# Attention: the third bfloat16 part of keys and queries, written by ScalarE in place of GpSimd

## The chip, the core and the metric

The kernel runs on one core of one Trainium2 chip. The metric is the device time of one execution in microseconds (us), the median of several; lower is better. The engines are TensorE (PE, its weight loads PEld), VectorE (DVE), ScalarE (ACT), GpSimd (POOL) and SyncE (SP), which here only issues transfers.

## What is computed

The reference is a decoder block on 16 sequences of 256 tokens of width 256: a state-space stage, cross-attention and a mixture of experts, each with a residual and a layer norm. The change lies in the attention:

```python
q = _apply_rope(q)
k = _apply_rope(k)
Q = split_heads(q @ Wq_w.T + Wq_b)
K = split_heads(k @ Wk_w.T + Wk_b)
V = split_heads(v @ Wv_w.T + Wv_b)
scores = jnp.einsum('bhqd,bhkd->bhqk', Q, K) / jnp.sqrt(jnp.float32(D_K))
attn = jax.nn.softmax(scores, axis=-1)
out = jnp.einsum('bhqk,bhkd->bhqd', attn, V)
```

There are 16 heads of depth 16 (`B, NH, D, L = 16, 16, 256, 256`), and the queries' source is `x`, the keys' and values' is the context.

## The kernel before

**Parts.** Scores are made with bfloat16 matmuls at a float32's precision. Each float32 query and key is written as three bfloat16 parts (`PARTS = 3`): the value rounded, the rest rounded, the rest of that. The matmul's depth holds six pairs of parts (`Q_ORDER`, `K_ORDER`), 16 rows each, and three rows more for the parts of the row maximum. ScalarE's `take_k(b)` and `take_q(b)` read the projected sequence from PSUM, add the bias and write the first part and the float32 (`kb`, `QT`). GpSimd's `split` makes the rest in four instructions on 128x512 elements: subtract the first part (L1533), cast to the second (L1534), subtract it (L1535), cast to the third (L1536). `link` makes GpSimd wait for its own last instruction. The fourth raises `k_split` or `q_split`.

**Transfers.** SP saves the parts to HBM (`save_k`, `save_q`, L1431), and reads them back as rows of the matmul's depth (`stack_q`, `stack_k`, L1439): six transfers of 64 KB for each half of the heads (`c` = 0 for heads 0 to 7, 1 for 8 to 15) and each of q and k. `move_max` (L1445) adds the three rows of maxima, `load_v` (L1451) the values, `load_ctx` (L1427) a later context. SP works these off in program order, and each step begins with its waits:

```python
for b in range(0, ROUNDS.stop):
    if b >= 1 and real(b + 1):
        stack_q(b + 1, 1)
        stack_k(b + 1, 1)
    if b >= 1 and real(b):
        move_max(b, 1)
...
    if real(b + 3):
        save_k(b + 3)
    if real(b + 1):
        move_max(b + 1, 0)
    if real(b + 3):
        save_q(b + 3)
```

Left out there are `load_v(b + 1)`, then `stack_q` and `stack_k` of `(b + 2, 0)`, ahead of `save_k`, and `load_ctx(b + CTX)` at the end of a pass.

**Rounds.** The attention runs in rounds of 16 heads, one sequence a round, and the engines keep to the same written order. In round `b` TensorE makes at each head the scores of sequence `b + 1` (L2081, for the row maxima, `ps_s`) and the transposed scores of sequence `b` (L2092, with the maxima in the matmul, `ps_t`). At head 8 both need the second half's rows (`c` = 1): the scores wait for the stacks, the transposed scores for the moved maxima too. Between heads it projects k at head 3 and q at head 5 (L2046), weighs the values (L2105), and turns the parts of the maxima (`turn_max`, L2069). DVE takes the row maxima (L1763), GpSimd splits them into parts (`split_max`, L1553 to L1557) and scatters routed rows (L1563). ScalarE takes the exponential of each head's transposed scores (`exps`, L1606), `take_k(b + 3)` at head 4 (L1656), `take_q(b + 3)` at head 6 (L1615), and copies the turned maxima (`take_max`, L1624) at heads 3 and 11. GpSimd's order in a round is `split_max(b, 1)`, six scatters, `split_k(b + 3)`, `split_max(b + 1, 0)`, `split_q(b + 3)`, `k_rope(b + 4)`.

Semaphores tie these together; every engine works off its own list in order.

Of the kernel before, what the change touches and what calls it, by code (L numbers as in the profile page):

```python
# [7 lines left out]
ALU = mybir.AluOpType  # L8
ACT = mybir.ActivationFunctionType
# [26 lines left out]
PARTS = 3  # L36
# [1263 lines left out]
def attention_phase(nc, dram, X, ident, front, ffn, signals, table, slots_dram):  # L1300
# [3 lines left out]
    with ExitStack() as ctx:  # L1304
        def sb(name, shape, dt=F32):
            return ctx.enter_context(nc.sbuf_tensor(name, shape, dt))
# [14 lines left out]
        QT, kb = sb("QT", [P, DC, L]), sb("kb", [P, DC, L])  # L1321
        q_parts, k_parts = sb("q_parts", [P, DC, PARTS, L], BF16), sb("k_parts", [P, DC, PARTS, L], BF16)
# [35 lines left out]
        k_saved, q_saved, pool_chain = front.k_saved, front.q_saved, front.chain  # L1358
        kr_made, k_split, q_split = front.kr_made, front.k_split, front.q_split
# [27 lines left out]
        def routed(b, step):  # L1387
            return b * SLOTS + step

        def real(b):  # L1390
            return 0 <= b < B
# [4 lines left out]
        def mask_at(b):  # L1396
            return b * 2 + 2

        COUNTS = ps_m[1][:, 0, 0:48].rearrange("p (i e) -> p i e", e=16)[:, :, 0:NE]
        ROUNDS = range(-1, B + 4)  # L1400
        SCALES = 6
# [109 lines left out]
        @block.gpsimd  # L1511
        def _(g):
            links = [front.LINKS]

            def link(ins):
                links[0] += 1
                ins.then_inc(pool_chain, 1)
                g.wait_ge(pool_chain, links[0])

            def k_rope(b):  # L1520
                g.wait_ge(ctx_in[b % CTX], 16 * (b // CTX + (b % CTX >= AHEAD)))
                if b >= 1:
                    g.wait_ge(p_k, b)
                nc.gpsimd.tensor_tensor(krope_a[:, :, :], ctxT[b % CTX][:, :, :], cos[:, :, :], ALU.mult)
                for c in range(DC):
                    last = nc.gpsimd.tensor_tensor(krope_b[:, c, :], ctxT[b % CTX][:, 1 - c, :], sin[:, c, :],
                                                   ALU.mult)
                link(last)
                nc.gpsimd.tensor_tensor(krope_a[:, :, :], krope_a[:, :, :], krope_b[:, :, :],
                                        ALU.add).then_inc(kr_made, 1)  # L1530

            def split(value, parts, done):
                link(nc.gpsimd.tensor_tensor(value, value, parts[0], ALU.subtract))  # L1533
                link(nc.gpsimd.tensor_copy(parts[1], value))  # L1534
                link(nc.gpsimd.tensor_tensor(value, value, parts[1], ALU.subtract))  # L1535
                nc.gpsimd.tensor_copy(parts[2], value).then_inc(done, 1)  # L1536

            def split_k(b):
                g.wait_ge(kb_made, b + 1)
                split(kb[:, :, :], [k_parts[:, :, a, :] for a in range(PARTS)], k_split)  # L1540

            def split_q(b):
                g.wait_ge(q_made, b + 1)
                split(QT[:, :, :], [q_parts[:, :, a, :] for a in range(PARTS)], q_split)

            def split_max(b, c):
                n = b * DC + c
                g.wait_ge(h_max, b * NH + (c + 1) * HC)
                if n >= 1:
                    g.wait_ge(p_n, n)  # L1550
                value = neg_max[:, b % 2, :, c * HC:(c + 1) * HC]
                parts = [n_parts[:, :, a, :] for a in range(PARTS)]
                link(nc.gpsimd.tensor_copy(parts[0], value))  # L1553
                link(nc.gpsimd.tensor_tensor(n_rest[:, :, :], value, parts[0], ALU.subtract))
                link(nc.gpsimd.tensor_copy(parts[1], n_rest[:, :, :]))
                link(nc.gpsimd.tensor_tensor(n_rest[:, :, :], n_rest[:, :, :], parts[1], ALU.subtract))
                nc.gpsimd.tensor_copy(parts[2], n_rest[:, :, :]).then_inc(n_split, 1)  # L1557

            def scatter(b, j):
                if j == 0:  # L1560
                    g.wait_ge(route_step, routed(b, SLOTS))
                for t in range(b * TT, (b + 1) * TT):
                    g.indirect_dma_start(  # L1563
                        out=slots_dram, out_offset=bass.IndirectOffsetOnAxis(ap=slot_of[:, j, t:t + 1], axis=0),
                        in_=X[:, t, :], in_offset=None).then_inc(sent, 16)

            for q in range(2):
                nc.gpsimd.memset(V[q][:, DK * NH:VS * NH], 1.0)
                nc.gpsimd.memset(V[q][:, (VS + DK) * NH:], 1.0).then_inc(pads_set, 1)
            k_rope(2)  # L1570
            split_max(0, 0)
            split_max(0, 1)
            split_k(2)
            k_rope(3)
            split_max(1, 0)
            for b in range(0, ROUNDS.stop):
                if b == B - 1:
                    g.wait_ge(sent, 16 * TT * TOPK * (b - 4))
                if real(b) and b >= 1:
                    split_max(b, 1)  # L1580
                if real(b - 4):
                    for j in range(TOPK):
                        scatter(b - 4, j)
                if real(b + 3):
                    split_k(b + 3)
                if b >= 1 and real(b + 1):
                    split_max(b + 1, 0)
                if real(b + 3):
                    split_q(b + 3)
                if real(b + 4):  # L1590
                    k_rope(b + 4)
                if b == 2:
                    g.wait_ge(route_in, 16 * len(route_loads))
                    nc.gpsimd.tensor_copy(tri_bf[:, :], tri[:, :]).then_inc(route_in, 1)
            g.wait_ge(sent, 16 * NT * TOPK)

        @block.scalar
        def _(act):
# [9 lines left out]
            def take_q(b):  # L1608
                act.wait_ge(p_q, b + 1)
                if b >= 1:  # L1610
                    act.wait_ge(q_split, b)
                    act.wait_ge(q_saved, 16 * b)
                for c in range(DC):
                    for to in (q_parts[:, c, 0, :], QT[:, c, :]):
                        last = nc.scalar.activation(to, ps_m[1][:, c, :], ACT.Identity,  # L1615
                                                    bias=bq[:, c:c + 1], scale=SCALE)
                last.then_inc(q_made, 1)

            def take_max(b, c):
                n = b * DC + c  # L1620
# [65 lines left out]
            for b in range(0, B):  # L1686
                for h in range(NH):
                    if real(b):
                        exps(b, h)
                    if b == 0 and h == 1:  # L1690
                        take_k(2)
                    if b == 0 and h == 2:
                        take_q(2)
                    if b >= SCALES and pieces and h in (0, 5, 7, 9):
                        step, at = pieces.pop(0)
                        step(*at)
                    if real(b) and later and h % 3 == 1:
                        dst, src, got = later.pop(0)
                        act.dma_start(dst, src).then_inc(got, 16)
                    if real(b) and h == (5 if b == 0 else 3):  # L1700
                        take_max(b, 1)
                    if real(b + 3) and h == (9 if b == 0 else 4):
                        take_k(b + 3)
                    if real(b + 3) and h == (10 if b == 0 else 6):
                        take_q(b + 3)
                    if real(b - 3) and h == 8:
                        take_mask(b - 3)
                    if real(b + 1) and h == 11:
                        take_max(b + 1, 0)
                    if real(b - 2) and h == 13:  # L1710
                        take_x2T(b - 2)
                    if real(b - 1) and h == 13:
                        layernorm_root(b - 1)
                    if real(b - 2) and h == 15:
                        take_logits(b - 2)
# [23 lines left out]
        def _(v):  # L1739
# [166 lines left out]
            def pick_slots(b):  # L1906
                v.wait_ge(counted, b + 1)
                nc.vector.tensor_tensor(picked[:, :, :, :], COUNTS[:, 0:TT, :].unsqueeze(2).to_broadcast([P, TT, TOPK, NE]),
                                        hot[:, :, :, :], ALU.mult)
                nc.vector.tensor_copy(table.next_row[:, 1 - b % 2, :], COUNTS[:, TT, :]).then_inc(route_step, 1)  # L1910

# [990 lines left out]
```

## Time and profile before

| | |
|---|---|
| median of 3 runs | 1839.59 us (1838.31 to 1841.24) |
| the profiled execution | 1840.77 us, span 1839.0 us |
| busy share of the span | PE 88%, PEld 57%, DVE 78%, ACT 63%, POOL 67% |
| mean granted TensorE clock | 0.956 of full |

The state-space stage takes the first half of the span, the attention rounds run from about 927 to 1283 us, and the experts follow. Busy shares are means over stages with different limits. In the rows below times are microseconds from the span's start unless marked ns; "<-" in brackets names what ended an engine's idle time. L numbers are lines of the kernel.

### The profile page before, as it was taken

The numbers are of one execution on the slowest core, as the hardware profiler recorded it, in microseconds if no ns is written. First come the engines' busy times: TensorE is split into PE (matmuls) and PEld (weight loads), VectorE is DVE, ScalarE is ACT, GpSimd is POOL, SyncE is SP. The second block draws the span as 40 slices with busy tenths as digits, with TensorE's granted clock in tenths as the row PEclk, the third lists the DMA queues.
The fourth block names the chain that finished last, engine by engine and source line by source line (L and its number), as shares of the span: only waits on it lengthen the run. The fifth ranks groups of instructions, "written<-read, shape, count | busy, mean of one in ns | idle before, by whom it ended". The sixth has DMA issues, their size and how long they took to land. (4 is left out here: it accounts for less than half of the span.)

```text
span 1839.0 us, 33182 instructions
## 1 busy us (share of the span) xinstructions
PE 1612.7 (88%) x9712; PEld 1053.9 (57%) x9713; DVE 1438.0 (78%) x2238; ACT 1166.0 (63%) x2734; POOL 1225.8 (67%) x894
## 2 busy tenths in 40 slices
PE   7788888888888888884679999998999999999997
PEld 5455554455555545452346666655876555555686
DVE  7899999999999999999768988986434444444488
ACT  4888888898888888886436666665223333333325
POOL 1999999999999999999655888864402333333300
PEclk9999999999999999997779999999999999999998
DMA  8646566544565664545247875642282222222262
GB/s 237 166 117 137 136 140 150 123 120 117 120 144 127 149 143 119 122 115 141 73 119 185 229 215 175 175 150 71 103 295 85 87 84 86 85 86 85 76 264 92
DMA packets 189614, 250.26 MB, mean 136 GB/s; under 512 B 25437, under 2 KB 124003, under 8 KB 187396
## 3 DMA queue, kind: packets, MB, share of 16 engines
q1 hardware_dynamic: 171076, 212.71, 44.3%
q0 software_dynamic: 9888, 27.80, 4.3%
q10 hardware_dynamic: 8512, 8.05, 1.5%
q8 instruction: 69, 1.13, 0.3%
q14 instruction: 69, 0.57, 0.1%
HBM read 179.88 MB, written 70.10 MB: 136 GB/s over the span
## 5 line engine op out<-in xcount | busy, mean ns | idle before, releaser
L802 DVE TENSOR_TENSOR_SCAN ps_h<-ps_h,inject 128x1024 f32<-128x1024 f32 x160 | 365.2, 2283 | 20.4 <-ACT ps_h L626 18.7
L401 POOL TENSOR_TENSOR inject<-common,bc_n 128x2048 f32<-128x2048 f32 x63 | 285.8, 4549 | 44.0 <-issue 44.0
L401 POOL TENSOR_TENSOR inject<-dx_n,bc_n 128x2048 f32<-128x2048 f32 x64 | 290.8, 4560 | 0.0
L626 ACT ACTIVATE ps_h<-common,a_neg 128x256 f32<-128x256 f32 x512 | 212.3, 462 | 77.3 <-DVE hc L815 67.7
L626 ACT ACTIVATE ps_h<-delta_n,a_neg 128x256 f32<-128x256 f32 x512 | 213.0, 461 | 32.9 <-DVE hc L815 25.3
L410 POOL TENSOR_TENSOR h_pool<-h_pool,bc_n 128x1024 f32<-128x1024 f32 x96 | 227.6, 2372 | 0.0
L1606 ACT ACTIVATE expT<-ps_t 128x512 f32<-128x512 f32 x256 | 149.0, 598 | 118.4 <-PE ps_t L2092 112.6
L802 DVE TENSOR_TENSOR_SCAN h_pool<-ps_h,inject 128x1024 f32<-128x1024 f32 x96 | 218.8, 2280 | 6.0 <-ACT ps_h L626 3.9
L1763 DVE TENSOR_REDUCE neg_max<-ps_s 128x2 f32<-128x512 f32 x256 | 172.6, 679 | 60.8 <-PE ps_s L2081 59.6
L2733 PE MATMUL ps_uh<-arena,s_xT 128*128 x440 | 210.5, 601 | 4.7 <-issue 4.6
L2437 POOL DMA_INDIRECT token_results<-common,e_y_row x82 | 80.0, 976 | 189.6 <-DVE common L2586 189.6
L815 DVE TENSOR_TENSOR hc<-ps_h,bc_n 128x1024 f32<-128x1024 f32 x160 | 195.7, 1223 | 5.8
L2573 DVE TENSOR_TENSOR common<-ps_uh,arena 128x512 f32<-128x512 f32 x110 | 76.0, 691 | 139.9 <-PE ps_uh L2733 139.9
L2463 ACT ACTIVATE common<-ps_aa 128x256 f32<-128x256 f32 x110 | 42.3, 384 | 189.2 <-PE ps_aa L2740 189.2
L1563 POOL DMA_INDIRECT slot_rows<-X,slot_of x96 | 94.2, 981 | 46.9 <-issue 24.7
L2748 PE MATMUL ps_yy<-e_down,common 128*128 x440 | 115.6, 386 | 0.2 <-issue 0.2
L2733 PEld LDWEIGHTS ps_uh<-arena,s_xT 128*128 128x128 f32 x440 | 74.9, 190 | 64.4 <-issue 63.9
L992 PE MATMUL ps_y<-h_pool,sel 128*32 128x256 f32 x768 | 60.9, 389 | 55.1 <-POOL h_pool L410 54.9
L992 PE MATMUL ps_y<-hc,sel 128*32 128x256 f32 x1280 | 98.8, 391 | 5.1 <-DVE hc L815 5.1
L2748 PEld LDWEIGHTS ps_yy<-e_down,common 128*128 128x128 f32 x440 | 74.9, 190 | 8.6 <-issue 0.4
L2105 PE MATMUL ps_o<-expT,V 128*32 128x256 f32 x1024 | 73.1, 404 | 0.2 <-ACT expT L1606 0.2
L992 PEld LDWEIGHTS ps_y<-h_pool,sel 128*32 128x32 f32 x768 | 20.9, 110 | 84.4 <-POOL h_pool L410 75.0
(347 smaller groups left out, 3590.3 us busy)
## 6 DMA issues: line engine op xcount, KB each, us to landing
common<-dup_rows SPq DMA_DIRECT2D x120, 256.0 KB, 5.8
bc_n<-bc_rows SPq DMA_DIRECT2D x64, 256.0 KB, 4.6
delta_n<-dup_rows SPq DMA_DIRECT2D x64, 256.0 KB, 4.4
dx_n<-dup_rows SPq DMA_DIRECT2D x64, 256.0 KB, 7.6
arena<-slot_rows SPq DMA_DIRECT2D x110, 136.0 KB, 2.1
arena<-token_results SPq DMA_DIRECT2D x8, 1536.0 KB, 18.7
dup_rows<-delta SPq DMA_DIRECT2D x32, 256.0 KB, 3.6
dup_rows<-dx SPq DMA_DIRECT2D x32, 256.0 KB, 3.8
```

The costliest lines, as they stand in the source:

```text
L401: nc.gpsimd.tensor_tensor(inject[:, at:at + 2, :, :], dx_n[c // 2][:, None, :, c % 2, :].to_broadcast([P, 2, JB, L]), bc_n[b % 2][:, 0, nq ...
L410: nc.gpsimd.tensor_tensor(h_pool[:, n % 2, :, :], h_pool[:, n % 2, :, :], bc_n[b % 2][:, 1, i % NQ:i % NQ + 1, :].to_broadcast([P, JB, L]) ...
L626: last = nc.scalar.activation(ps_h[k % 2][:, j, :], delta_n[c // 2][:, j, c % 2, :], ACT.Exp, scale=a_neg[:, c, nq, j:j + 1])
L802: nc.vector.tensor_tensor_scan(out.rearrange("p j t -> p (j t)"), ps_h[k % 2][:, :, :].rearrange("p j t -> p (j t)"), inject[:, k % RING, ...
L815: nc.vector.tensor_tensor(hc[:, n % HCS, :, :], ps_h[k % 2][:, :, :], bc_n[b % 2][:, 1, i % NQ:i % NQ + 1, :].to_broadcast([P, JB, L]), AL ...
L992: last = nc.tensor.matmul(ps_y[c % 2][j * EB:(j + 1) * EB, 0, :], sel[:, :], part[:, j, :], start=False, stop=stop)
L1563: g.indirect_dma_start(out=slots_dram, out_offset=bass.IndirectOffsetOnAxis(ap=slot_of[:, j, t:t + 1], axis=0), in_=X[:, t, :], in_offset= ...
L1606: nc.scalar.activation(expT[:, h % (2 * HG), :, :], ps_t[h % 2][:, :, :], ACT.Exp).then_inc(h_exp, 1)
L1763: nc.vector.tensor_reduce(neg_max[:, b % 2, :, h], ps_s[h % 2][:, :, :], AXX, ALU.max, negate=True).then_inc(h_max, 1)
L2437: g.indirect_dma_start(out=y_dram, out_offset=bass.IndirectOffsetOnAxis(ap=y_row[:, t % ROWS:t % ROWS + 1], axis=0), in_=y[j][:, 0, :], in ...
L2733: last = nc.tensor.matmul(ps_h[j % 2], xT[j % 2][:, k, :], w1[:, bass.ds(e, 1), k, :], start=(k == 0), stop=(k == DC - 1))
L2748: last = nc.tensor.matmul(ps_y[j % 2], aT[j % 2][:, k, :], w2[:, bass.ds(e, 1), k, :], start=(k == 0), stop=(k == FEC - 1))
```

## The change

The third cast leaves GpSimd. Its third step now raises `pool_chain` without GpSimd waiting for it, and ScalarE writes the third part in a copy of its own: of the keys behind the exponential of head 12 of the same round, of the queries behind that of head 2 of the following round. In round 0 the copies of the keys stand at heads 4 (sequence 2) and 15 (sequence 3); sequence 2's queries are split by DVE as before. SP's list and the semaphores that it waits for stay as they are.

```diff
+        k_rest_at, q_rest_at = {}, {}
...
-            def split(value, parts, done):
+            def split(value, parts):
                 link(nc.gpsimd.tensor_tensor(value, value, parts[0], ALU.subtract))
                 link(nc.gpsimd.tensor_copy(parts[1], value))
-                link(nc.gpsimd.tensor_tensor(value, value, parts[1], ALU.subtract))
-                nc.gpsimd.tensor_copy(parts[2], value).then_inc(done, 1)
+                nc.gpsimd.tensor_tensor(value, value, parts[1], ALU.subtract).then_inc(pool_chain, 1)
+                links[0] += 1
+                return links[0]
...
-                split(kb[:, :, :], [k_parts[:, :, a, :] for a in range(PARTS)], k_split)
+                k_rest_at[b] = split(kb[:, :, :], [k_parts[:, :, a, :] for a in range(PARTS)])
...
-                split(QT[:, :, :], [q_parts[:, :, a, :] for a in range(PARTS)], q_split)
+                q_rest_at[b] = split(QT[:, :, :], [q_parts[:, :, a, :] for a in range(PARTS)])
...
+            def last_part_k(b):
+                act.wait_ge(pool_chain, k_rest_at[b])
+                nc.scalar.activation(k_parts[:, :, PARTS - 1, :], kb[:, :, :], ACT.Copy).then_inc(k_split, 1)
+
+            def last_part_q(b):
+                act.wait_ge(pool_chain, q_rest_at[b])
+                nc.scalar.activation(q_parts[:, :, PARTS - 1, :], QT[:, :, :], ACT.Copy).then_inc(q_split, 1)
...
+                    if b == 0 and h == 4:
+                        last_part_k(2)
+                    if real(b + 3) and h == (15 if b == 0 else 12):
+                        last_part_k(b + 3)
+                    if b >= 1 and real(b + 2) and h == 2:
+                        last_part_q(b + 2)
```

## Rows read from the trace of the kernel before

**Rows 1.** The page: TensorE's granted clock, tenths of full, in 40 slices.

```profile
PEclk9999999999999999997779999999999999999998
```

**Rows 2.** Windows, round 8: PE, PEld, DVE, ACT, POOL busy; clock, DMA share, GB/s.

```profile
1113.00:1134.65 21.65, 20.62 (x183) 14.39 (x181) 19.32 (x56) 14.89 (x36) 18.75 (x29) 1.00 0.57 175
```

**Rows 3.** Waits, 870 to 1300: us in total, times, longest.

```profile
PE ps_m L2069 <- POOL n_parts L1557: 8.9, 12, 3.5
```

**Rows 4.** Timeline of SP, end of round 7 and round 8: start, length.

```profile
1110.17 0.44 SPq L1431 DMA_DIRECT2D q_rows<-q_parts  x1
1110.65 0.43 SPq L1427 DMA_DIRECT2D ctxT<-in_ctxT  x1
1111.59 3.83 SPq L1439 DMA_DIRECT2D Qs<-q_rows  x6
1115.51 2.76 SPq L1439 DMA_DIRECT2D Ks<-k_rows  x6
1118.32 1.98 SPq L1445 DMA_DIRECT2D common<-nT  x3
1120.40 0.58 SPq L1451 DMA_DIRECT2D V<-v_rows  x1
1122.36 2.76 SPq L1439 DMA_DIRECT2D common<-q_rows  x6
1125.22 3.68 SPq L1439 DMA_DIRECT2D common<-k_rows  x6
```

**Rows 5.** Timeline of ScalarE: round 0 heads 14, 15; round 7 head 12; round 8 heads 2, 3.

```profile
955.24 1.08 ACT L1606 ACTIVATE expT<-ps_t 128x512 f32<-128x512 f32 x2 [0.93 <-PE ps_t L2092]
...
1108.02 0.57 ACT L1606 ACTIVATE expT<-ps_t 128x512 f32<-128x512 f32 x1
...
1115.49 0.60 ACT L1606 ACTIVATE expT<-ps_t 128x512 f32<-128x512 f32 x1 [0.59 <-PE ps_t L2092]
1116.91 0.60 ACT L1606 ACTIVATE expT<-ps_t 128x512 f32<-128x512 f32 x1 [0.82 <-PE ps_t L2092]
```

**Rows 6.** Timeline of TensorE, round 8: heads 0 and 8, projection of k.

```profile
1113.00 0.38 PE L2092 MATMUL ps_t<-common 99*128 99x256 bf16 x2
...
1116.71 1.89 PE L2046 MATMUL ps_m<-krope_a,common 128*128 128x256 f32 x8
...
1124.75 0.38 PE L2092 MATMUL ps_t<-common 99*128 99x256 bf16 x2
```

**Rows 7.** Line 1536 on GpSimd: ns min/median/max, first and last start, forms.

```profile
L1536 POOL CAST k_parts<-kb x14: 609/609/955, 936.5 to 1213.7; 128x512 bf16<-128x512 f32 x14
L1536 POOL CAST q_parts<-QT x13: 609/609/610, 956.8 to 1218.6; 128x512 bf16<-128x512 f32 x13
```

**Rows 8.** Timeline of SP: moves of the maxima for rounds 1 and 3.

```profile
954.12 2.01 SPq L1445 DMA_DIRECT2D Qs<-nT  x3
...
999.48 2.04 SPq L1445 DMA_DIRECT2D Qs<-nT  x3
```

**Rows 9.** Timeline of TensorE: the starts of rounds 1 and 3.

```profile
957.30 0.39 PE L2092 MATMUL ps_t<-Qs,Ks 99*128 99x256 bf16 x2 [1.00 <-DMA Qs<-nT]
...
1004.33 0.39 PE L2092 MATMUL ps_t<-Qs,Ks 99*128 99x256 bf16 x2 [0.28 <-DMA Qs<-nT]
```

**Rows 10.** Timeline of TensorE: stops in rounds 1, 7 and 13.

```profile
963.23 0.37 PE L2069 MATMUL ps_m<-ident_bf,n_parts 128*24 128x128 bf16 x2 [3.51 <-POOL n_parts L1557]
...
964.36 3.62 PE L2046 MATMUL ps_m<-krope_a,common 128*128 128x256 f32 x8
...
1102.88 0.39 PE L2081 MATMUL ps_s<-common 96*128 96x256 bf16 x2 [0.84 <-DMA common<-k_rows]
...
1226.69 0.39 PE L2081 MATMUL ps_s<-common 96*128 96x256 bf16 x2 [1.17 <-DVE neg_max L1763]
...
1229.29 0.61 PE L2081 MATMUL ps_s<-common 96*128 96x256 bf16 x2 [0.97 <-DVE neg_max L1763]
```

**Rows 11.** Windows: part of round 13.

```profile
1228.00:1235.00 7.00, 6.03 (x31) 2.73 (x29) 4.08 (x12) 1.93 (x4) 3.14 (x8) 0.51 0.54 167
```

## The prediction

> **What bounds the kernel now.** I read the page first, for where the attention stage lies and what TensorE's clock does there; then the stage by rounds; then the waits; then the queues of SP, ScalarE and TensorE through one round, side by side. The page's clock line shows full clock through the attention rounds with dips at their two ends only [rows 1]. Round 8 as TensorE counts it, from the first transposed scores of one sequence to those of the next, takes 21.65 us, with PE busy 20.62 of them, DVE 19.32, POOL 18.75 and ACT 14.89 [rows 2]. So TensorE sets the round, with 1.0 us to spare, and ScalarE, which is to get the work, has 6.8 us free. GpSimd holds TensorE up little: over the whole stage PE waited 8.9 us for the parts of the row maxima, 3.5 of them at one place [rows 3].
>
> The view that decides is SP's queue [rows 4]. It issues all transfers in the order written, and hardly rests: the save of q at 1110.17, the load of the context, twelve stack transfers from 1111.59, three moves of the maxima whose issue ends at 1120.30, the load of V, twelve more stacks, the save of k. What is issued first in a round is needed by head 8, in the middle of that same round: TensorE starts the transposed scores of head 8 at 1124.75 [rows 6].
>
> **The change, part by part.**
>
> *GpSimd loses two casts a round*, 609 ns each, 27 in all [rows 7], and the wait behind the third step. It is on TensorE's path only where PE waits for L1557. At most 8.9 us come back. The one long wait of 3.51 us [rows 10] lies in round 1, whose start is delayed (below), which uses the same time; of the other 5.4 us I take 1, since where this wait goes the next one binds, DVE's row maxima, with 19.32 us of work in the round [rows 2]. Ends: 0 and 5.4.
>
> *ScalarE gains two copies a round* of 128x512. None is in the trace. The nearest rows are its exponential of that shape, 0.57 to 0.60 us [rows 5], and GpSimd's own cast, 0.61 [rows 7]; they all but agree, and I take 0.60. Head 2 of round 8 ends at 1116.09 and the engine is then idle for 0.82 before head 3 [rows 5]: the copy lies in that gap. At head 12 up to 0.6 us push the next exponentials, which have the 6.8 us of spare time to catch up. Without that cover it would be 1.2 a round. The operands are ready: GpSimd ends both splits ahead of their copies.
>
> *The copy of q is late for SP; this is the main term.* The save of q still stands at the end of a pass of SP's loop, ahead of the next pass's stacks and moves, and now waits for head 2 of the following round. Before, it was issued at 1110.17, ahead of the round's start at 1113.00 [rows 4, 6]. After, with the round in the same place: head 2 ends 1116.09; the copy starts 0.1 before that, as one exponential follows another, and ends 1116.59. Then come 0.44 for the save, 0.43 for the context and 0.13 of gaps, so the stacks start at 1117.59 and not 1111.59: 6.00 us late. The moves of the maxima, behind them, end their issue at 1126.30 instead of 1120.30. From there to landing two rows give bounds: issue ended 956.13 and PE was released at 957.30, 1.2 us; 1001.52 and 1004.33, 2.8 us [rows 8, 9]. I take 1.7, since transfers queue behind the stacks. TensorE may start at 1128.0 and not 1124.75: it stands 3.3 us (2.75 to 4.35). What was slack, 1120.30 + 1.7 against 1124.75 or 2.75 us, is too small for 6.00. This repeats each round, since the next head 2 shifts with it: nothing gives the time back, because TensorE has 1.0 us of slack in a whole round. Rounds 2 to 12 have this form, 11 x 3.3 = 36 us (30 to 48). Rounds 1 and 13 stall elsewhere ahead of head 8 [rows 10], which covers most of it; nothing is counted for them.
>
> *The copy of k* delays SP less. Head 12 of round 7 ends 1108.59 [rows 5], the copy 1109.1, the save's issue 1109.6, the moves 1111.6, landing 1112.8 to 1114.4, where TensorE starts the next round's transposed scores at 1113.00 [rows 6]: from 0.2 early to 1.4 late. SP is free in time: its second twelve stacks, now starting right behind V, end about 1133.4, when k's copy, itself pushed 3.3 us, ends. I take 0.25 for 12 rounds, 3 us (0 to 17). In round 0 the copy stands behind head 15, whose exponential ends at 956.3 [rows 5]: copied by 956.8 and saved by 957.2, so the first maxima of round 1 move at 957.2 and not 954.12 [rows 8]. These 3.1 us are the delay which the 3.51 us wait absorbs.
>
> *The clock.* After an idle of 3.51 us the granted clock fell: the eight matmuls at 964.36 took 3.62 us where the same eight took 1.89 in round 8 [rows 6, 10]. In round 13 stops of 1.17 and 0.97 us, 2.6 us apart, were followed by a granted clock of 0.51 over 7 us, the 1.2 GHz level [rows 10, 11]; a single stop of 0.84 us in round 7 brought no dip of the clock line [rows 1, 10]. The new stop of 3.3 us resembles the first two. If 7 us of half clock begin in or at its end and some 3.3 of them are the stop, 3.5 us of work at half speed lose about 1.7. The bounds are 0 and 3.0 a round (half of the 6.03 us in which PE was busy in that window [rows 11]). I take 1.6: 11 x 1.6 = 18 us. The Trainium skill, "TensorE: Matmul & The Clock Gate", section "HAM oscillation — how this bites in real kernels", tells of a kernel whose wait for each tile's transfer put the clock back at every tile; by it each of the eleven stops would pay, as in the sum. By the single row of 0.84 us alone none would, as in the first rival.
>
> Sum: 36 + 3 + 18 - 1 = +56. The profiled execution took 1840.77 us, 1839.0 of it span; the median is 1839.59, 1.2 below. Forecast 1840.8 + 56 - 1.2 = 1895 us, 3.0% slower.
>
> **The rivals.**
>
> *The clock holds* (0.13). Each stop is broken by the scores of head 8, whose own stacks land first, and no piece is long. For it speaks the 0.84 us row, against it the separate stops of round 13. Then +36 + 3 - 1: 1877.
>
> *Everything at its upper end* (0.07): landings of 2.8 us for both q and k and half clock for all the work after each stop: 48 + 17 + 33 = +98, 1938.
>
> *Not slower: the transfers keep their cover* (0.05 faster, 0.05 same). The place is the moves for head 8. If the stacks behind a late save issued or landed so much faster that the moves end by 1123.0 (1124.75 less 1.7), TensorE would not stop, and GpSimd's lighter load alone would count: up to 5.4 us, 1835, or 1 us and no change. It needs 3.3 of 6.00 us back. For it: the six stacks at 1115.51 took 2.76 us and those at 1111.59 took 3.83 [rows 4], so issue can be quicker; but that is 1.1, not 3.3.
>
> **How the numbers follow.** The forecast's case has 0.70, with its own range 1868 to 1922. With the clock rival it makes 0.83, and the range 1860 to 1922 covers both: below, stops of 2.75 us with no clock loss, less the full GpSimd gain (+25, 1865), and a little; above, the forecast with landings half-way up. Left out are the upper-end case and the two that are not slower. Slower by over 0.2% (about what a measurement of this kernel can tell from no change): 0.90; within: 0.05; faster: 0.05.
>
> **What the profile after would show.** SP's save of q starts about 0.5 us behind the end of head 2's exponential, in rounds 1 to 13, and SP stands idle before it from the moves of k's round on; first stacks about 4.6 us into the round rather than 1.4 ahead of it. PE waits for moves or stacks of head 8, about 3.3 us, in rounds 2 to 12; rounds of 25 to 27 us; dips of the clock in the middle of the stage. ScalarE's copies last near 0.6 and end before the next exponential's scores are there. L1557's waits shrink. The forecast fails if the stacks start late but head 8 finds its rows, or if the clock line stays full (then 1877).

## The result, and the profile after

The changed kernel takes 1901.82 us (median of 5 runs, 1898.75 to 1905.38) against 1839.59 (1838.31 to 1841.24): a ratio of 1.0343, interval 1.0325 to 1.0362. It is 3.4% slower; 1895 was forecast. The profiled execution took 1899.71 us with a span of 1897.9, 58.9 longer than before.

The page of the changed kernel (busy time and share of the span, instructions; then the granted clock in tenths, 40 slices) tells where to look:

```profile
PE 1626.6 (86%) x9712; PEld 1055.9 (56%) x9713; DVE 1436.8 (76%) x2238; ACT 1178.4 (62%) x2761; POOL 1209.0 (64%) x867
...
PEclk9999999999999999978788997998999999999999
```

The full clock that the middle of the attention stage had [rows 1] is gone: dips now lie all through the stage. From the first exponential to the last the stage grew from 356.0 to 417.4 us, by 61.4, so all of the loss is in it. Its rounds are counted from their first exponential, a stop is the time in which TensorE stands idle ahead of head 8's first scores and first transposed scores, and low clock is the time with the granted clock at the lower level, 1.2 GHz:

| round | before, us | after, us | stop after, us | low clock after, us |
|---|---|---|---|---|
| 0 and 1 | 56.0 | 59.8 | | |
| 1 alone | 25.29 | 29.25 | 4.88 | 10.2 |
| 6 | 21.88 | 23.84 | 1.91 | 0 |
| 7 | 22.56 | 37.65 | 11.32 | 13.7 |
| 9 | 21.65 | 25.73 | 2.74 | 3.4 |
| 11 | 21.88 | 23.92 | 2.03 | 0 |
| 2 to 12, sum | 239.3 | 296.1 | 38.4 | 54.6 |
| 13 to 15 | 60.6 | 61.6 | | |

The windows of rounds 9 and 7 after (length; PE, PEld, DVE, ACT, POOL busy; clock, DMA share, GB/s) answer to [rows 2]:

```profile
1183.12:1208.84 25.72, 22.24 (x184) 14.82 (x181) 19.46 (x56) 15.82 (x38) 17.93 (x26) 0.93 0.52 148
1118.30:1155.95 37.65, 24.06 (x182) 15.40 (x182) 21.06 (x63) 15.79 (x37) 18.32 (x28) 0.82 0.66 153
```

TensorE set the round with 1.0 us idle; in round 9 it is idle for 3.5, and its same 184 or so matmuls take 1.6 us longer at a clock of 0.93. ScalarE has 0.9 us more to do, GpSimd 0.8 less. No engine has become a new bound.

SP's queue after (start, length of the issue, transfer), rounds 7 and 9, answers to [rows 4]:

```profile
1121.88 0.34 SPq L1432 DMA_DIRECT2D q_rows<-q_parts  x1
1122.27 0.65 SPq L1501 DMA_DIRECT2D slot_rows<-in_spare_rows  x1
...
1123.64 3.12 SPq L1440 DMA_DIRECT2D common<-q_rows  x6
1126.86 6.73 SPq L1440 DMA_DIRECT2D common<-k_rows  x6
...
1179.69 1.99 SPq L1446 DMA_DIRECT2D Qs<-nT  x3
1186.76 0.34 SPq L1432 DMA_DIRECT2D q_rows<-q_parts  x1
1187.14 0.46 SPq L1428 DMA_DIRECT2D ctxT<-in_ctxT  x1
1187.71 3.13 SPq L1440 DMA_DIRECT2D common<-q_rows  x6
1190.95 2.97 SPq L1440 DMA_DIRECT2D common<-k_rows  x6
1193.96 2.00 SPq L1446 DMA_DIRECT2D Qs<-nT  x3
...
1205.27 0.34 SPq L1432 DMA_DIRECT2D k_rows<-k_parts  x1
```

In round 9 SP issues nothing for 5.1 us after the moves at 1179.69; then the save of q is out at 1186.76 and the stacks begin at 1187.71. ScalarE's queue says what it waited for: head 2's exponential and the copy behind it (then heads 8 and 12's copy):

```profile
1185.62 0.60 ACT L1608 ACTIVATE expT<-ps_t 128x512 f32<-128x512 f32 x1 [0.60 <-PE ps_t L2108]
1186.11 0.62 ACT L1627 ACTIVATE q_parts<-QT 128x512 bf16<-128x512 f32 x1
1187.03 0.60 ACT L1608 ACTIVATE expT<-ps_t 128x512 f32<-128x512 f32 x1 [0.30 <-PE ps_t L2108]
...
1198.10 0.60 ACT L1608 ACTIVATE expT<-ps_t 128x512 f32<-128x512 f32 x1 [3.13 <-PE ps_t L2108]
...
1204.63 0.61 ACT L1623 ACTIVATE k_parts<-kb 128x512 bf16<-128x512 f32 x1
```

The copy costs ScalarE nothing: 0.62 us in a gap that leaves 0.30 of idle time. It ends at 1186.73, and SP's save is issued 0.03 us later, 3.2 us into the round; before, that save led TensorE's start of the round by 2.8 us [rows 4, 6]. Rounds 2 to 12 all have the save 3.15 to 3.22 us behind their first exponential. Then TensorE: head 8 of round 1 and of round 7; of round 9 head 0, head 8 and a later pair; head 8 of round 10:

```profile
973.18 0.61 PE L2097 MATMUL ps_s<-common 96*128 96x256 bf16 x2 [4.88 <-DMA common<-k_rows]
...
1140.34 0.61 PE L2097 MATMUL ps_s<-common 96*128 96x256 bf16 x2 [10.74 <-DMA common<-k_rows]
...
1183.12 0.38 PE L2108 MATMUL ps_t<-Qs,Ks 99*128 99x256 bf16 x2
...
1197.45 0.39 PE L2097 MATMUL ps_s<-common 96*128 96x256 bf16 x2 [2.74 <-DMA common<-k_rows]
1197.68 0.38 PE L2108 MATMUL ps_t<-Qs,Ks 99*128 99x256 bf16 x2
...
1199.07 0.61 PE L2097 MATMUL ps_s<-common 96*128 96x256 bf16 x2
...
1221.47 0.39 PE L2097 MATMUL ps_s<-Ks,Qs 96*128 96x256 bf16 x2 [1.07 <-DMA Ks<-k_rows]
1222.56 0.39 PE L2108 MATMUL ps_t<-common 99*128 99x256 bf16 x2 [0.70 <-DMA common<-nT]
```

In round 9 it stops 2.74 us, and the releaser is the stack of the keys for head 8, whose issue ended at 1193.92: it landed 3.5 us later. The moves, whose issue ended at 1195.96, were in time for the transposed scores 0.23 us after. In round 10 it stops twice, 1.07 us for the stacks and then 0.70 us for the moves; such a second wait, of 0.14 to 0.70 us, stands in eight of the rounds 2 to 12. The pair at 1199.07 takes 0.61 and not 0.38 us: the lower clock. The waits of 925 to 1345 say the same in sums (total us, times, longest), first those of SP:

```profile
SPq L1432 <- ACT q_parts L1627: 66.3, 13, 6.7
SPq L1432 <- ACT k_parts L1623: 36.2, 10, 8.2
```

Then those of the engines in the same stretch:

```profile
POOL n_parts L1555 <- DVE neg_max L1779: 97.5, 16, 14.2
...
PE ps_s L2097 <- DMA common<-k_rows: 29.8, 8, 10.7
...
PE ps_s L2097 <- DMA Ks<-k_rows: 12.0, 6, 3.5
...
PE ps_t L2108 <- DMA common<-nT: 7.2, 9, 1.9
```

TensorE's waits for GpSimd [rows 3] have left the list; the lighter GpSimd now waits 97.5 us for DVE's maxima, where it waited 33.1 before. The stacks hold TensorE for 41.8 us in the whole stage.

### The profile page after: what moved, and what is told of

Its sections match the earlier page's. It is cut to its first block and busy times, and to the rows that moved or that the text cites. A ratio compares the mean times of both kernels' runs of the same rounds, so it can differ in the third digit from the quotient of the medians.

```text
span 1897.9 us, 33182 instructions
## 1 busy us (share of the span) xinstructions
PE 1626.6 (86%) x9712; PEld 1055.9 (56%) x9713; DVE 1436.8 (76%) x2238; ACT 1178.4 (62%) x2761; POOL 1209.0 (64%) x867
## 5 line engine op out<-in xcount | busy, mean ns | idle before, releaser
L992 PE MATMUL ps_y<-h_pool,sel 128*32 128x256 f32 x768 | 61.4, 392 | 53.1 <-POOL h_pool L410 52.9
L2097 PE MATMUL ps_s<-common 96*128 96x256 bf16 x256 | 56.6, 309 | 47.4 <-DMA common<-k_rows 29.8
L2121 PE MATMUL ps_o<-expT,V 128*32 128x256 f32 x1024 | 77.2, 423 | 0.2 <-ACT expT L1608 0.2
```

What stands on the lines that cost most here:

```text
L992: last = nc.tensor.matmul(ps_y[c % 2][j * EB:(j + 1) * EB, 0, :], sel[:, :], part[:, j, :], start=False, stop=stop)
```

## The experiments

Before was run beside each batch (medians from 1837.68 to 1839.0); ratios are against it. In the first group the rival is that ScalarE's added copies themselves cost the time.

**q alone.** Of the keys, GpSimd writes the third part again.

```diff
-                k_rest_at[b] = split(kb[:, :, :], [...])
+                k_rest_at[b] = split(kb[:, :, :], [...], k_split)
...
-                    if real(b + 3) and h == (15 if b == 0 else 12):
-                        last_part_k(b + 3)
```

> ScalarE writes the third part of the queries at head 2 of the following round; the keys' stays with GpSimd. Theory (the save of q stands in SP's queue ahead of the next round's stacks and waits for head 2): nearly the whole loss stays, 1885 to 1905 us, with stops of 2 to 4 us at head 8. Rival (the copies load ScalarE and push its exponentials, each copy the same): half of the loss, about 1870 us.

1898.81 us, 1.0351 (1.0303 to 1.0400): the copy of q alone brings all of the loss. In round 9 TensorE's queue has the same stop:

```profile
1191.35 0.39 PE L2097 MATMUL ps_s<-common 96*128 96x256 bf16 x2 [3.11 <-DMA common<-k_rows]
```

**k alone.** The same for the queries.

```diff
-                q_rest_at[b] = split(QT[:, :, :], [...])
+                q_rest_at[b] = split(QT[:, :, :], [...], q_split)
...
-                    if b >= 1 and real(b + 2) and h == 2:
-                        last_part_q(b + 2)
```

> ScalarE writes the third part of the keys at head 12; the queries' stays with GpSimd. Theory: 1838 to 1848 us, at most the few us that the late first round and a late move of the maxima cost. Rival (ScalarE's load): about 1870 us.

1843.08 us, 1.0021 (1.0000 to 1.0042). Rounds 9 to 12 take 21.65 us each. What is left lies in round 7, 29.24 us against 22.56. At the start of round 1 TensorE now waits 3.2 us for the moves, but rounds 0 and 1 together take 52.5 us against 56.0. TensorE's waits, 925 to 1290, are small:

```profile
PE ps_s L2099 <- DMA common<-k_rows: 3.0, 2, 2.2
...
PE ps_t L2110 <- DMA Qs<-nT: 5.4, 4, 3.2
PE ps_t L2110 <- DMA common<-nT: 4.0, 5, 1.4
```

**The save of q behind the stacks.** Everything of the change stays, ScalarE's copies too; only SP's list is put in another order.

```diff
+                if b >= 1 and real(b + 2):
+                    save_q(b + 2)          # behind stack_q, stack_k; ahead of move_max(b, 1)
...
-                if real(b + 3):
-                    save_q(b + 3)          # end of the pass
```

> The whole change, ScalarE's copies where the change put them, but SP's save of q moved into its next pass, behind the twelve stacks for head 8 and ahead of the moves of the maxima. Theory: SP no longer stands ahead of the stacks, the stops at head 8 go, 1835 to 1848 us. Rival (ScalarE's load, or the third part being late for anything else): stays near 1900 us, since ScalarE does the same work at the same heads.

1841.83 us, 1.0017 (1.0000 to 1.0034). SP's queue in round 9, whose first exponential starts at 1134.71:

```profile
1133.37 2.99 SPq L1440 DMA_DIRECT2D common<-q_rows  x6
1136.47 3.15 SPq L1440 DMA_DIRECT2D common<-k_rows  x6
1139.67 0.45 SPq L1432 DMA_DIRECT2D q_rows<-q_parts  x1
1140.17 2.03 SPq L1446 DMA_DIRECT2D Qs<-nT  x3
```

The stacks lead the round again, the save finds its copy done, and rounds 9 to 12 take 21.65 or 21.66 us. Only round 7 stands out, with 27.67: there TensorE waits 2.75 us for the moves. So 60 of the 62 us were the place of one save in the queue, and the rival falls: ScalarE does the same work here.

**The copy of q earlier: head 14 of its own round, and head 0.** Two sizes of the same delay.

```diff
-                    if b >= 1 and real(b + 2) and h == 2:
-                        last_part_q(b + 2)
+                    if real(b + 3) and h == 14 and b >= 1:
+                        last_part_q(b + 3)
+                    if b == 1 and h == 2:
+                        last_part_q(3)
```

> The whole change, but the copy of the queries stands at head 14 of its own round (round 0 has it at head 2 of round 1 as in the change), SP's queue unchanged. Theory: the stacks start some 2 us late and not 6, which the 2.75 us of slack cover, 1838 to 1855 us. Rival (ScalarE's load): near 1900 us.

1851.24 us, 1.0068 (1.0045 to 1.0091). The save leads the round by 1.1 us again, and rounds 9 to 12 take 21.65 to 21.67. The rest of the loss lies in round 1 (33.1 us against 25.3) and round 7 (31.4 against 22.6); the profiled execution, 1862.48 us, was the longest of nine, so these show the places and not the size in the median.

```diff
-                    if b >= 1 and real(b + 2) and h == 2:
+                    if b >= 1 and real(b + 2) and h == 0:
```

> The whole change, but the copy of the queries stands at head 0 of the following round in place of head 2, some 2.1 us sooner. Theory: the stops at head 8 shorten by that, to under 1.5 us, and few are followed by the lower clock: 1848 to 1872 us. Rival (a save behind the round's start costs a whole turn of the queue, wherever it falls): within 10 us of 1900.

1866.63 us, 1.0158 (1.0133 to 1.0182), the save 1.14 us into the round. Rounds 8 to 12 are back at 21.66 to 21.85 with no stop; rounds 2 to 5 and 7 still stop (0.6 to 3.3 us, and 7.2). The loss grows with the delay: 12, 28, 62 us for head 14, head 0 and head 2.

**The clock: matmuls in the stop.** TensorE repeats 16, or 8, identity matmuls ahead of head 8 in eleven rounds; the scores then overwrite what they leave. Each has two records in the trace.

```diff
+                if h == HC and 3 <= b <= 13:
+                    pe.wait_ge(h_max, k - 1)
+                    for i in range(16):
+                        nc.tensor.matmul(ps_s[h % 2][:, 0, 0:P], ident[:, :], ident[:, :], start=True, stop=True)
```

> The whole change, and TensorE runs 16 matmuls of 128x128 on the identity, some 1.9 us, ahead of the scores of head 8 in rounds 2 to 12, where it would stand; their results are overwritten by the scores. Theory (about a third of the loss is the lower clock behind the stops): the clock stays up in most of these rounds, 1880 to 1893 us. Rival (the loss is the length of the stops alone): the same 1900 us, or a little more where the filler is longer than the stop.

1901.34 us, 1.0349 (1.0326 to 1.0372): the expected gain did not come. The low clock in rounds 2 to 12 did fall, from 54.6 to 13.7 us, but the 16 matmuls fill more than the stop: rounds 8 to 12 take 25.32 us each, the undisturbed 21.65 and 3.67 of filler.

> The whole change with the filler cut to 8 matmuls, some 1.8 us (16 took 3.67 us a round by that run's round length, longer than most stops, so that run could not tell). Theory (the clock behind the stops costs about a quarter of the loss): the filler ends inside nearly all stops, dips of the clock in rounds 2 to 12 become few, 1882 to 1893 us. Rival (stops alone): 1899 to 1904 us.

With 8 of them 1899.72 us, 1.0343 (1.0315 to 1.0371), low clock 30.2. Round 9 on TensorE:

```profile
1191.98 2.05 PE L2095 MATMUL ps_s<-ident 128*128 128x128 f32 x16
...
1195.08 0.39 PE L2101 MATMUL ps_s<-common 96*128 96x256 bf16 x2 [1.05 <-DMA common<-k_rows]
```

That round has no dip and takes 24.17 us, not 25.73; but round 1 and others were longer, and no gain shows in the time. A price of the dips can only be read from traces. Without the identity matmuls, TensorE's work in rounds 2 to 12 (its busy time, 1982 records each) took 226.8 us before, with no low clock; 230.3 with 16 of them, 237.5 with 8, and 247.8 after. That is 0.26 to 0.38 us for each us of low clock, and 21.0 in all. The timed runs neither confirm nor refute it.

**The spare rows.** Why does round 7 stop for 11 us? SP writes 1.9 MB of spare rows once, just between the late save and the stacks (line 1501 above). This kernel writes them eight passes later.

```diff
-                if b == SCALES:
+                if b == B - 2:
```

> The whole change, but SP's write of the spare rows (1.9 MB) goes from the end of pass 6 to the end of pass 14. Theory (round 7's stop of 11 us comes of that write, which now runs between the late save of q and the stacks): round 7 becomes like its neighbours, 1886 to 1893 us. Rival (round 7 is long for another reason): 1900 us.

1903.02 us, 1.0356 (1.0332 to 1.0381): no gain, where one was expected. Yet the place was right. TensorE at head 8 of rounds 7 and 11:

```profile
1140.69 0.39 PE L2097 MATMUL ps_s<-common 96*128 96x256 bf16 x2 [3.41 <-DMA common<-k_rows]
...
1241.33 0.61 PE L2097 MATMUL ps_s<-common 96*128 96x256 bf16 x2 [2.50 <-DMA common<-k_rows]
```

Round 7 fell from 37.65 to 26.12 us, its stop from 11.3 to 3.6. But rounds 1, 5, 9, 11 and 12 took 2.9, 3.1, 1.6, 4.0 and 3.2 us more, some of them ahead of the edit's place. Rounds 1 and 5 run the same code in both kernels, so with these stops the length of a round differs from one execution to another by some 3 us. Why rounds 9, 11 and 12 took more, and why the medians agree so closely, stays open.

```diff
-                if b == SCALES:
+                if b == B - 2:             # in the kernel before
```

> The kernel before with nothing but the write of the spare rows moved to pass 14. Theory: round 7 loses its 0.84 us stop and little else changes, 1836 to 1840 us, so what the reordered kernels are below this is what the change itself gives. Rival (the gain of the reordered kernels is that of the spare rows): this one is as fast as they are.

1838.58 us, 1.0005 (0.9994 to 1.0017): with the old queue the same write was all but hidden: round 7 takes 21.88 us without it and 22.56 with it.

**A repaired version.** The save of q behind the stacks, the spare rows late, and in the second one also round 0's copy of k at head 12.

> The save of q behind the twelve stacks (as in the run of that name) and the write of the spare rows in pass 14. Theory: round 7's excess of 6 us in that run goes, GpSimd's lighter load is left: 1831 to 1838 us, a little under the kernel before. Rival (the copies on ScalarE cost as much as they give): 1838 to 1842 us.

1837.04 us, 0.9991 (0.9975 to 1.0008). Round 7 takes 21.64, where it took 27.67 with the reorder alone. Round 1 still begins with a wait:

```profile
955.77 0.61 PE L2108 MATMUL ps_t<-Qs,Ks 99*128 99x256 bf16 x2 [2.56 <-DMA Qs<-nT]
```

```diff
-                    if real(b + 3) and h == (15 if b == 0 else 12):
+                    if real(b + 3) and h == 12:
```

> As the run with the save of q behind the stacks and the late spare rows, and the copy of the keys stands at head 12 in round 0 too, in place of head 15. Theory (head 15 there made the maxima of round 1 land 3 us late): 1832 to 1837 us, under the kernel before by 0.1 to 0.3%. Rival (round 1 waits for GpSimd anyway, so the start does not matter): 1836 to 1839 us.

1832.02 us, 0.9971 (0.9954 to 0.9989). The same place, and what waits in round 1 next:

```profile
953.64 0.39 PE L2108 MATMUL ps_t<-Qs,Ks 99*128 99x256 bf16 x2 [1.18 <-DMA Qs<-nT]
...
957.87 0.27 PE L2085 MATMUL ps_m<-ident_bf,n_parts 128*24 128x128 bf16 x2 [1.82 <-POOL n_parts L1559]
```

This beats both kernels. The intervals of the two versions overlap; in the profiles the stage took 351.6 and 348.6 us. Of these 3.0 us only 0.6 are idle time of TensorE in rounds 0 and 1 (10.6 and 10.0 us); there its clock was also higher, 0.97 against 0.90. Rounds 7 to 12 take 21.64 to 21.66 us each.

**The repaired list without the change.** Is that gain the lighter GpSimd, or SP's new list alone? Here the kernel before gets the same list: the save of q behind the stacks, the spare rows late.

```diff
+                if b >= 1 and real(b + 2):
+                    save_q(b + 2)          # in the kernel before
...
-                if real(b + 3):
-                    save_q(b + 3)
-                if b == SCALES:
+                if b == B - 2:
```

> The kernel before (GpSimd makes all three parts), with the save of q behind the stacks and the spare rows late, as in the repaired version; ScalarE's copies are not in it. If the repaired version (1832 us) owes its gain to GpSimd's lighter load, this kernel shows none: 1836 to 1841 us, rounds 10 to 12 at 21.88, round 1 near 25.3 with the wait for GpSimd. If the new place of the save in SP's list brings the gain by itself, it comes to 1830 to 1834 with round 1 near 22.8.

1839.16 us, 1.0007 (0.9997 to 1.0017): the list alone gives nothing. The same two places of round 1:

```profile
956.48 0.39 PE L2092 MATMUL ps_t<-Qs,Ks 99*128 99x256 bf16 x2 [1.26 <-DMA Qs<-nT]
...
962.38 0.27 PE L2069 MATMUL ps_m<-ident_bf,n_parts 128*24 128x128 bf16 x2 [3.49 <-POOL n_parts L1557]
```

The wait for GpSimd is 3.49 us, against 1.82 with the casts on ScalarE, and rounds 8 to 12 take 21.88 to 21.90 against 21.64 to 21.66. So moving the casts is worth 7 us by the medians, 1839.16 against 1832.02, once SP's list fits. Of these the profiles have 2.5 in the stage (351.1 against 348.6). The other 4.2 of their spans' difference lie outside it, where the two run the same code: 2.3 of them ahead of the first exponential, which in the profiles of this case comes anywhere from 925.2 to 928.4 us. So the medians show a gain clear of their intervals, and how much of the 7 us comes from the attention stage stays open.

## Why the prediction came out as it did

**SP's order: right.** The save of q waits for head 2, 3.2 us into the round, with everything behind it. Forecast were stacks 4.6 us behind TensorE's start of the round; in round 9 they start 4.59 behind it (1187.71 less 1183.12), and the moves end their issue 12.84 behind it, where 13.30 were forecast. Moving one save in the list took nearly all of the loss away, with ScalarE's copies still made.

**What binds at head 8: near, with the stacks left out.** The step names "the moves of the maxima, behind them", as what TensorE stands for, and takes no landing time for the stacks. In the trace most of the stop stands ahead of the scores, which need only the stacks: these landed 2.1 to 4.3 us behind the end of their issue in rounds 2 to 12, round 7 left out. That is little later than the 1.8 to 3.6 of the same rounds before; there the issue ended 5.7 to 7.3 us ahead of head 8, which covered it. But by the trace's semaphores the moves landed last in ten of the eleven rounds, by 0.1 to 1.2 us, and 1.1 to 2.8 us behind their issue (round 7 left out; 1.7 was the forecast). So the forecast landing of the moves told about when the stop ends. By these times earlier stacks alone would have given back little, but no run moved them alone. That the two landings fall so close together was not foreseen.

**The size of the stop: right as a sum, in part by luck.** "Rounds 2 to 12 have this form, 11 x 3.3 = 36 us" is 38.4 as a sum, and made up otherwise. Ten rounds stopped for 2.7 us in the mean, 0.6 less than forecast; round 7 stopped for 11.3, or 8.0 more. The spare rows, which SP writes in that pass, were not in the sum. Round 7 had no slack to give: before, its stacks released TensorE 6.7 us behind the end of their issue, after a wait of 0.84 us [rows 10]:

```profile
1092.87 3.35 SPq L1439 DMA_DIRECT2D common<-k_rows  x6
```

The prediction used that row for the clock alone and took one slack for all rounds. TensorE's idle time in rounds 2 to 12 grew from 12.53 to 48.25 us, by 35.7; 38 were forecast with the small terms.

**Rounds 1 and 13: put at nothing.** "Rounds 1 and 13 stall elsewhere ahead of head 8, which covers most of it; nothing is counted for them" failed for round 1. There the save of q came 4.5 us behind the first exponential, TensorE stopped 4.88 us for the stacks, and the round took 4.0 us more. Rounds 0 and 1 together took 3.8 more and rounds 13 to 15 1.0: with these the stage grew by 61.4 us, where the forecast had 56.

**The copy of k: small, but elsewhere.** The term of 3 us stands against 4 in the kernel with k alone, with an interval from 0 to 8. It was to come as 0.25 us in each of 12 rounds; the trace has it in round 7 alone, where the spare rows are. "These 3.1 us are the delay which the 3.51 us wait absorbs" is borne out as far as the traces tell. With k alone TensorE waits 3.18 us for the moves at the start of round 1 and no longer for GpSimd there, and in rounds 0 and 1 it is idle for 10.3 us; two kernels without the copies, before and the one with only the spare rows late, have 8.7 and 10.3.

**ScalarE and GpSimd: as forecast.** 0.61 to 0.63 us against 0.60, in gaps. The gain of 1 us for GpSimd can't be seen behind the stops; in the repaired version the medians show one, and it is larger.

**The clock: near in the trace, not shown by a timed run.** 18 us were forecast for rounds 2 to 12. There TensorE's work took 21.0 us more, with 54.6 us of low clock. Eight of the eleven rounds had a dip, which began in the stop or up to 1.6 us behind it; round 7 had 13.7 us. Rounds 6, 11 and 12, with stops of 1.91, 2.03 and 1.16 us, had none, but round 10 with 1.77 had one: the length of the stop alone doesn't tell. In the kernel of which the Trainium skill tells, "TensorE: Matmul & The Clock Gate", section "HAM oscillation — how this bites in real kernels", the wait for a tile's transfer set the clock back at every tile. Here a stop did so in eight rounds of eleven, so the trace agrees in part only. The rival in which the clock holds falls by the clock line of the profile's page. Since both kernels with filler stayed at 1900, the price rests on the sums of the traces.

## What to carry to other kernels

Where one queue issues transfers in a written order, a transfer whose data becomes later delays everything behind it: move the producer and the place in the queue together, and look for rare large transfers that the delay now uncovers. Take the slack from every round, not from one: the round with the large transfer had none. An engine with 7 us to spare in a round can still put its work where 62 us are lost.

## What the runs showed of the hardware beyond that

Landing stretches behind a large transfer. In round 7, behind the 1.9 MB write, TensorE was released 6.7 us after the issue of the last six stacks had ended, in both kernels. In the other rounds from 2 to 12 the stacks landed 2.1 to 4.3 us behind the end of their issue after the change, and 1.8 to 3.6 before. Issue is another matter: these six stacks took 6.73 us to issue after the change and 3.35 before, behind the same write, so the write alone doesn't explain the 6.73, and its cause stays open.
